# Reordering a one-core recommendation tower: first spread, turns, a pick and row sums change places

### What is the reference?

```python
e = jnp.stack([tbl_0[ids[:, 0]], ..., tbl_38[ids[:, 38]]], axis=1)   # 512 x 39 x 64
s = jnp.sum(e, axis=-1)
z = s[:, _ROW] * s[:, _COL]          # np.triu_indices(39, k=1): 741 pairs
h = jnp.concatenate([z, dense_ctx], axis=1)
h = jnp.maximum(h @ W_top1 + b_top1, 0.0)
h = jnp.maximum(h @ W_top2 + b_top2, 0.0)
y = h @ W_top3
```

### What does the change do?

The order of instructions changes on four engines; what is computed stays. On TensorE, two fillers move from ahead of the first spread to behind it, `spread_cols(2)`, the fifth group's spreads and `add_up(0)` change places, the two MASK fillers go and two others come after turn 3, one filler before `pick(2)` goes, turns 2 and 3 and `pick(6)` stand elsewhere among the products of layer 1, and the second half of `layer1_early(3)` is split around turns 7 and 8. On VectorE, `sum_rows(2, 0)`, `cut_low` and the splits of group 1 run ahead of `mask_picked(0)`. On ScalarE, `copy_sums(0)` comes later and `sum_big(1, 2, 4)` is split in two around `copy_turned(2)`. In the load queue, the first-layer blocks in slots 2 and 6 go ahead of the second half of group 6 and of group 7.

```diff
+            def load_half(g, h):
+                a, b = col0[fields_of(g, h)[0]] * D, col0[fields_of(g, h)[-1] + 1] * D
+                sp.dma_start(table[:, a:b], tables[a * P:b * P].rearrange("(p l) -> p l", p=P)).then_inc(table_in[g][h], 16)
...
             load_w1(slot(1, False))
-            load_table(6)
-            load_table(7)
+            load_half(6, 0)
             load_w1(slot(2, False))
             load_w1(slot(1, True))
+            load_half(6, 1)
+            load_half(7, 0)
             load_w1(slot(3, False))
@@ ScalarE
             make_mask(1)
-            copy_sums(0)
             make_mask(2)
             copy_dense()
             onehots(4)
+            copy_sums(0)
...
             copy_turned(1, z_t[:, 1, 0:P], P)
+            sum_big(1, 2, 3)
             copy_turned(2, z_t[:, 2, 0:P], P)
             copy_sums(5)
-            sum_big(1, 2, 4)
+            sum_big(1, 3, 4)
@@ VectorE
             sum_rows(1, 1)
-            mask_picked(0)
-            sum_rows(2, 0)
             cut_low(1, 2)
             split_mid(1)
             split_low(1)
+            sum_rows(2, 0)
+            mask_picked(0)
             sum_rows(2, 1)
@@ TensorE
-            HALF = (range(0, NB1 // 2), range(NB1 // 2, NB1))
+            HALF = (range(0, NB1 // 2), range(NB1 // 2, NB1), range(2, 3), range(3, 4))
...
             pe.wait_ge(filler_made, 1)
-            fill(10)
+            fill(8)
             pe.wait_ge(signs_in, 16)
             pe.wait_ge(bits_made, 1)
             spread(0)
-            fill(3)
+            fill(5)
...
             spread_cols(1)
             fill(4)
+            spread_cols(2)
+            fill(3)
+            spread_rows(4, 0)
             add_up(0)
-            fill(2)
-            spread_cols(2)
-            fill(2)
-            spread(4)
+            spread_rows(4, 1)
+            fill(1)
             spread_cols(3)
             pick(1)
...
             spread_rows(6, 0)
-            fill(3)
+            fill(2)
             pick(2)
...
             layer1_one(0, 1, 0, 2)
-            layer1_one(0, 1, 1, 2)
             pe.wait_ge(early_rows, 3)
             turn(2, [(0, 2)])
+            layer1_one(0, 1, 1, 2)
             add_up(5)
-            fill(2, MASK)
             layer1_one(0, 2, 0, 3)
+            layer1_one(0, 2, 1, 3)
             pe.wait_ge(late_rows, 1)
             turn(3, [(2, 1), (3, 1)])
-            layer1_one(0, 2, 1, 3)
+            fill(2)
             layer1_late(1, 0, 4)
...
             layer1_one(1, 2, 0, 6)
+            pick(6)
             pe.wait_ge(early_rows, 6)
             turn(6, [(0, 3), (1, 3)])
             layer1_one(1, 2, 1, 6)
-            pick(6)
             layer1_early(3, 0, 7)
             add_up(6)
             pick(7)
-            layer1_early(3, 1, 7)
+            layer1_early(3, 2, 7)
             pe.wait_ge(late_rows, 2)
             turn(7, [(2, 2), (3, 2)])
+            layer1_early(3, 3, 7)
             pe.wait_ge(early_rows, 7)
             turn(8, [(0, 4), (1, 4)])
```

More of the change, by code:

```diff
@@ L203, in load_ids @@
                 sp.dma_start(ids_s[:, i, :], ids_rep[i]).then_inc(ids_in[i], 16)
+            def load_half(g, h):
+                a, b = col0[fields_of(g, h)[0]] * D, col0[fields_of(g, h)[-1] + 1] * D
+                sp.dma_start(table[:, a:b], tables[a * P:b * P].rearrange("(p l) -> p l", p=P)).then_inc(table_in[g][h], 16)
             def load_table(g):
[L206 to L210, removed]
+                load_half(g, 0)
+                load_half(g, 1)
             def load_w1(c):
```

### What did one profiled run look like?

How to read it: one execution, slowest core, us unless ns; L and a number is a source line. 1 busy time by engine, 2 the same in 40 slices (tenths; PEclk the granted TensorE clock), 3 DMA queues, 4 the chain that set the end, 5 groups by cost and what they waited for, 6 DMA issues and landing times.

```text
span 64.9 us, 1071 instructions
## 1 busy us (share of the span) xinstructions
PE 60.5 (93%) x339; PEld 34.8 (54%) x339; DVE 43.1 (66%) x127; ACT 32.1 (49%) x78; POOL 39.3 (61%) x46
## 2 busy tenths in 40 slices
PE   3999799999999999999989999989999999999950
PEld 1331122332232343244658897656989998996930
DVE  1022889499998999999869996754966304912220
ACT  0613999997999684679062112141258622010700
POOL 6078867877876886787788778868867870000000
PEclk9999999999999999999999999999999999999999
DMA  0899999999999999999999995111100210000000
GB/s 0 216 309 369 405 396 413 381 388 386 382 392 375 396 381 375 385 393 363 366 374 386 360 368 178 43 20 37 34 20 20 39 22 20 0 10 0 0 0 1
DMA packets 6763, 14.62 MB, mean 225 GB/s; under 512 B 1891, under 2 KB 2534, under 8 KB 6758
## 3 DMA queue, kind: packets, MB, share of 16 engines
q1 hardware_dynamic: 5046, 13.21, 55.5%
q0 software_dynamic: 1280, 1.31, 7.3%
q10 hardware_dynamic: 432, 0.03, 0.4%
HBM read 14.55 MB, written 0.00 MB: 224 GB/s over the span
## 4 chain that ended last, share of the span: by engine, by line
PE 44%; DMA 28%; SPq 21%; issue 2%; DVE 1%; ACT 1%; DVEq 0%
PE bank L668 28%; DMA w_s<-in_w 28%; SPq L210 15%; PE bank L729 11%; PE bank L664 3%; SPq L213 2%; SPq L203 2%; PE bank L640 1%; SPq L222 1%; SPq L224 1%; DVE h_w L519 1%; SPq L216 1%; ACT z_t L303 1%; PE bank L650 0%; PE bank L717 0%
## 5 line engine op out<-in xcount | busy, mean ns | idle before, releaser
L257 POOL DMA_INDIRECT rows_b<-in_big_table,idx x40 | 38.2, 954 | 13.6 <-issue 11.9
L668 PE MATMUL bank<-z_t,w_s 128*128 128x128 f32 (+2 forms) x128 | 25.0, 336 | 0.6 <-ACT z_t L303 0.2
L408 DVE TENSOR_REDUCE parts<-table 128x20 f32<-128x1280 f32 (+2 forms) x15 | 20.2, 1346 | 2.2 <-DMA table<-in_small_tables 2.1
L668 PEld LDWEIGHTS bank<-z_t,w_s 128*128 128x128 f32 x128 | 18.2, 191 | 4.4 <-issue 2.7
L629 PE MATMUL bank<-filler 128*128 128x512 bf16 x56 | 17.8, 427 | 1.1 <-DVE filler L373 1.1
L271 ACT ACTIVATE onehot<-bank 128x1024 bf16<-128x1024 f32 (+1 forms) x15 | 14.0, 1014 | 2.5 <-PE bank L613 2.4
L629 PEld LDWEIGHTS bank<-filler 128*128 128x128 bf16 x56 | 4.5, 105 | 8.0 <-issue 6.0
L303 ACT COPY z_t<-bank 128x256 f32<-128x256 f32 (+2 forms) x10 | 3.4, 351 | 10.0 <-PE bank L664 10.0
L445 DVE TENSOR_TENSOR z<-s 128x160 f32<-128x160 f32 (+11 forms) x27 | 6.5, 258 | 2.7 <-ACT s L285 2.6
L729 PE MATMUL bank<-w_s,h 128*128 128x256 f32 x32 | 7.6, 381 | 0.0
L432 DVE TENSOR_TENSOR masked<-bank,col_mask 128x512 bf16<-128x512 f32 (+1 forms) x8 | 5.5, 690 | 1.9 <-issue 1.0
(11 more groups left out here) (34 smaller groups left out, 28.8 us busy)
## 6 DMA issues: line engine op xcount, KB each, us to landing
table<-in_small_tables SPq DMA_DIRECT2D x9, 640.0 KB, 13.6
w_s<-in_w SPq DMA_DIRECT2D x11, 256.0 KB, 17.3
table<-in_small_tables SPq DMA_DIRECT2D x5, 512.0 KB, 5.7
rows_b<-in_big_table,idx POOLq DMA_INDIRECT x40, 4.4
w_s<-in_w SPq DMA_DIRECT2D x1, 512.0 KB, 14.6
ids_s<-in_ids_rep SPq DMA_DIRECT2D x3, 128.0 KB, 3.7
table<-in_small_tables SPq DMA_DIRECT2D x1, 320.0 KB, 18.2
tail<-in_tail_rows SPq DMA_DIRECT2D x1, 256.0 KB, 13.4
```

Of the source, the lines that this page charges most:

```text
L257: nc.gpsimd.indirect_dma_start(rows_b[:, t, f, :], None, big_tables[f], bass.IndirectOffsetOnAxis(ap=idx[:, i:i + 1], axis=0)).then_inc(ga ...
L408: nc.vector.tensor_reduce(parts[:, f:f + n, 0:c], src, AX.X, ALU.add).then_inc(rows_summed, 1)
L668: w = nc.tensor.matmul(low[n][:, a:b], w1_s[:, slot(c, is_late), n * P:(n + 1) * P], z_t[:, c, a:b], start=c == 0, stop=last, skip_group_c ...
```

### What were the times without the change?

| what | before |
|---|---|
| time, median of 3 (lowest to highest) | 67.05 us (66.57 to 71.09) |
| profiled execution: its time, its span | 66.74 us, 64.9 us |
| TensorE (PE) busy | 60.5 us, 93% |
| VectorE (DVE) busy | 43.1 us, 66% |
| ScalarE (ACT) busy | 32.1 us, 49% |
| GpSimd (POOL) busy | 39.3 us, 61% |
| filler products | 56, 17.8 us |
| DMA, slices 5 to 24 of 40 | 360 to 413 GB/s |
| granted TensorE clock | 1.000 over the span |

### Did it help?

The kernel now needs 2.4% more time.

The change brought no gain. In the first comparison the changed kernel took 68.69 us (median of 4, 67.83 to 70.05) against 66.93 us, a ratio of 1.024, interval [1.018, 1.030]. A few executions of each of these kernels are longer than the rest by 2% and more, most of them with a lower mean granted clock; the ratios leave most of these out, but the profiled execution of the first comparison, which took 70.05 us, is one.

A forecast was written before the change was run, and what follows sets the result against it. The prediction took TensorE's instruction order to bound the second half, with VectorE nearly full before; 0.7 + 0.2 + 0.24, about 1.1 us off 67.05, gave 65.9 us, range 65.0 to 66.9.

The forecast's parts named there:

- The first spread and ScalarE's copies come about 0.88 us sooner: At the start, two of ten fillers (ten took 4.44 us) go behind the first spread, bringing spread and copies 0.88 us sooner.
- VectorE fills its 0.88 us wait with row sums, and 0.7 us of that lasts to the first turn: Before the first masking: loaded row sums fill VectorE's wait; two more fillers before the second pick leave 0.7 of 0.88 us.
- What the first turn gains, the end gains: From first turn to kernel end: the 0.7 us counts whole in the sum; at most some 2.0 us can come out.
- Net 0.2 us from the MASK fillers and the third weights, and 0.24 us from the split products: Middle: 0.81 us removed, new fillers cost up to 0.59, weights' wait vanishes; the split hides TensorE's 0.24 us copied-turn wait.
- The seventh pick takes most of VectorE's 0.61 us wait away: Among layer-1 products: the earlier seventh pick removes most of VectorE's 0.61 us wait, so VectorE lets the turns keep pace.
- The strongest way to the other side: Start and later sums: half-pace fillers leave spreads no sooner, second pick delays VectorE, later table halves stall sums; about 67.5 us.

The follow-up runs named there:

- the second trace of the change: The changed kernel run once more with no edit: 67.23 us against 67.24 us for the kernel before, ratio 0.9993; the traced execution took 67.04 us.

### Why was the prediction wrong?

The prediction was 65.9 us, 1.1 us less than before. On record the changed kernel took 68.69 us, and in ten further executions 67.23 us against 67.24 us: no gain. The main cause is that the changed order on TensorE puts more work between the third column spread and the second pick: from the start of one to the start of the other it takes 2.53 us instead of 1.48 us. So the second pick starts at 16.59 us instead of 15.97 us (16.07 to 16.59 us over four traces with the changed order, 15.97 and 16.20 us in two with the old one), and VectorE gives back there what it saved at the first pick. With the four fillers between this spread and this pick taken out, the distance was 1.48 us again, VectorE did not wait, and the first turn came at 24.30 us instead of 25.58 us; with the first weights sooner as well, the kernel took 66.16 us, 0.9895 [0.9854, 0.9936] of the kernel before.

- *The first spread and ScalarE's copies come about 0.88 us sooner.* Right in kind, mis-sized: in the second trace of the change the first spread starts at 4.78 us instead of 5.43 us, 0.65 us, and ScalarE's run of copies begins only 0.44 us sooner (5.42 us instead of 5.86 us), as does the first pick (11.72 us instead of 12.16 us). The spread also needs bits of the ids that VectorE makes; in the trace of the changed kernel with the first weights loaded sooner, TensorE sat 0.39 us for them ahead of it.
- *VectorE fills its 0.88 us wait with row sums, and 0.7 us of that lasts to the first turn.* This step failed. The 0.88 us did go, but VectorE then waited 1.68 us for the second pick. ScalarE makes the second column mask only after the fourth group's one-hots, and the third column spread starts right behind this mask in both kernels, at 14.49 us before and at 14.06 us now. Before, the first sums and two fillers ran ahead of that spread, at little cost, as TensorE could not start it sooner; now TensorE sits 0.65 us there, and the first sums, two more fillers and the fifth group's spreads in two parts stand behind it. The prediction saw the two fillers and charged 0.18 us; the distance grew by 1.05 us. The first turn came at 25.58 us (25.02 to 25.58 us over the four traces of kernels that keep this order); with the old order it came at 25.13 us, and at 25.42 us in the trace of the kernel before with its first two weight blocks exchanged. So of the 0.7 us nothing is seen at the first turn.
- *What the first turn gains, the end gains.* This step failed too, unseen. The first product of layer 1 also needs its weights, which in the kernel before were issued at 10.46 us and landed 15.9 us later, at about 26.36 us, just ahead of the product's start at 26.56 us. By that trace, a front sooner by 0.7 us would have kept 0.2 us. The run without the four fillers shows the limit: the turn 0.83 us sooner than before, then 0.67 us of idle time for the weights.
- *Net 0.2 us from the MASK fillers and the third weights, and 0.24 us from the split products.* Mis-sized. From the first product to the last group the kernel before takes 34.14 us (26.56 to 60.70) and the changed one 33.99 us (27.00 to 60.99): 0.15 us in place of 0.44 (up to 0.24 us in the traces of the changed kernel without the four fillers). The wait for the third weights went (with the old load order put back it is there, 0.40 us), but the two new fillers take 0.72 us from their start to the next product (34.51 to 35.23), nearly the 0.81 us of the old pair. And two short gaps stand in the chain of waits of the changed kernel (start, length, what), one right ahead of the moved seventh pick and one behind the product that follows the turn after it; that the pick, moved ahead of the turn, no longer covers what follows it is a likely reason, which no run shows:

```profile
38.99 0.13 issue
39.12 0.40 PE bank L643 x4
39.52 0.37 PE bank L667 x2
39.89 0.45 PE bank L671 x4
40.33 0.11 issue
```

- *The seventh pick takes most of VectorE's 0.61 us wait away.* It did, and the wait came back at the next step: VectorE sits 1.24 us for the copied sums at 41.86 us, where it was 0.30 us before.
- *The strongest way to the other side*, TensorE no sooner through its spreads, the second pick keeping VectorE waiting and row sums stalled by the table halves that were moved back, at about 67.5 us, came in one of its parts: VectorE did wait for the second pick. The first spreads did start sooner, and no row sums wait for tables after 11.5 us in any trace of the change.

What stays open: why the first comparison was 2.4% longer. Of its executions only the one of 70.05 us left a trace. In that one TensorE waited 1.76 us for the first weights, and the granted clock was at half until about 32 us, together 3.3 us. The kernel before with the first two weight blocks exchanged has the same two steps in its trace of 70.12 us, so that a late first block can lead there. It does not explain all: two of the other three executions of the first comparison, of 67.83 and 68.73 us, had a mean granted clock of 1.000. Nor is it shown to be the only way to a low clock: without the four fillers and with the first weights sooner, three of twelve executions took 71.28 to 72.31 us at mean clocks of 0.88 to 0.90, and none of them left a trace. That the change makes such executions more frequent is not shown: none of its ten later executions was above 67.92 us.

### What carries over to other kernels?

When a wait is filled with other work, look up what ends the next wait of the same engine, and whether its producer has moved the other way; here one engine's 0.88 us came back as 1.68 us one step on. Work that ran while an engine had to wait for another one cost little; moved behind that wait, it delayed everything after it. Before a saving is carried from one stage to the next, list everything that the next stage's first instruction waits for, with the slack of each: here a load that landed 0.2 us ahead of its use capped the gain at about 0.2 us, though it shows as no wait at all in the profile before. And one trace and four executions are too little to judge one per cent of a kernel whose executions spread over several.

### What did the runs show of the hardware?

The load of the first weights is issued at about 10 to 11 us behind the same bytes in both kernels. It landed at about 26.36 us (15.9 us after its issue at 10.46) in the trace of before, at 28.4 us (17.4 us after 11.0) in the first one of the change and at 25.8 us (15.7 us after 10.1) in the second, while the DMA rate over 20 to 25 us was 384, 383 and 385 GB/s. A landing time read from one trace is thus good to no better than some 2 us here. The Trainium skill, "DMA: Bandwidth & Descriptors", section "Why a DMA increments its semaphore by 16 and not by 1", says that a transfer's parts run on up to 16 engines that finish independently and that it has landed only with the last; that one late part made the 28.4 us is shown by no run here.

In two traces an idle time of TensorE, of 1.76 and of 1.58 us, was followed by half the granted clock. In the case of 1.58 us this came only after the products had begun again: they start at 28.51 us, and the stretch from 28 to 30 us is still at 1.00. The 0.67 us of the run without the four fillers was not followed by it: its clock is 1.000 over the span.
